# A graph layer with gathered rows: tiles of 128 edges, an unrolled loop, packed loads and a store in four parts

## The edit

- Tiles hold 128 edges and groups 512, so there are 157 tiles in 40 groups, and the last group has one tile of 32 edges. Nodes are cut into ten chunks of 128, the last with 98 rows.
- The loop over pairs is unrolled in every engine's program, inside the loop over passes.
- Inputs are packed on the host: `lin1` with `x` transposed, destinations with edge lengths, the weights, the biases. All source indices come in one load ahead of the loop.
- `xf` is stored in four transfers, each behind the copy that it needs, and the output in four as well.
- The rings are eight groups deep for gathered rows and four pairs deep for edge attributes (two before). The first edges are loaded inside the loop. Indices are no longer loaded in it.
- `x` and the node weights are loaded within the loop at pair 4, and `x` plus the bias is computed at pair 6.
- One `hit` and one `onehot` instruction cover a pair instead of a group, and the empty first scatter falls away.
- The destinations by group are loaded first on ScalarE's queue, and their minimum and maximum are computed ahead of the clamped lengths.

```diff
-TILE = 125
+TILE = 128
+TILES = -(-EDGES // TILE)
 ...
+EDGE_SLOTS = 4
+GATHER_SLOTS = 8
+MESSAGE_SLOTS = 4
...
         @block.sync
-            sp.dma_start(xT_sb[:, :], xT).then_inc(x_loaded, 16)
-            sp.dma_start(lin1_sb[:, :], lin1_w).then_inc(x_loaded, 16)
-            sp.dma_start(dist[:, :], weightT).then_inc(tables_loaded, 16)
-            sp.dma_start(dstg_i[:, :], dst_groups).then_inc(tables_loaded, 16)
-            sp.dma_start(dst_i[:, :, :].rearrange("p g t -> p (g t)"), dstT).then_inc(tables_loaded, 16)
...
-            sp.wait_ge(xf_copied, 3)
-            sp.dma_start(xf_dram.rearrange("(c p) f -> p c f", p=TILE), xf_sb[:, :, :]).then_inc(xf_stored, 16)
-            sp.dma_start(x_sb[:, :, :], x_nodes.rearrange("(c p) f -> p c f", p=TILE)).then_inc(late_loaded, 16)
-            sp.dma_start(lin2_sb[:, :], lin2_w).then_inc(late_loaded, 16)
...
+            sp.dma_start(lin1_xT_sb[:, 0:x_split], lin1_xT[:, 0:x_split]).then_inc(x_first_loaded, 16)
+            sp.dma_start(lin1_xT_sb[:, x_split:FEAT + NODES], lin1_xT[:, x_split:FEAT + NODES])\
+                .then_inc(x_second_loaded, 16)
+            sp.dma_start(tables[:, :, :], edge_tables).then_inc(tables_loaded, 16)
+            sp.dma_start(src_idx[:, :], srcT).then_inc(src_loaded, 16)
+
+            xf_rows = xf_dram[0:FULL_CHUNKS * TILE, :].rearrange("(c p) f -> p c f", p=TILE)
+            for k, (c0, c1) in enumerate(chunk_cuts):
+                sp.wait_ge(xf_copied, k + 1)
+                full = min(c1, FULL_CHUNKS)
+                sp.dma_start(xf_rows[:, c0:full, :], xf_sb[:, c0:full, :]).then_inc(xf_stored, 16)
+            sp.dma_start(xf_dram[FULL_CHUNKS * TILE:NODES, :], xf_sb[0:REST, FULL_CHUNKS, :]).then_inc(xf_stored, 16)
+
+            sp.wait_ge(passes_ready, 1)
...
+                for k in range(PAIRS):
+
+                    sp.wait_ge(l1_done, r * GROUPS + 2 * k + 2)
+                    for b in range(2):
+                        n = edges_of(2 * k + b)
+                        sp.dma_start(edge_in[b * ODD_BASE:b * ODD_BASE + EDGE_FEAT, k % EDGE_SLOTS, 0:n],
+                                     edge_attrT[k, b, :, 0:n]).then_inc(edge_loaded[k % EDGE_SLOTS], 16)
+                    if k == EDGE_SLOTS:
+
+                        sp.dma_start(x_sb[:, 0:FULL_CHUNKS, :],
+                                     x_nodes[0:FULL_CHUNKS * TILE, :].rearrange("(c p) f -> p c f", p=TILE))\
+                            .then_inc(late_loaded, 16)
...
         @block.gpsimd
-            pool.wait_ge(xf_stored, 16)
-            pool.wait_ge(plan_ready, 1)
+            pool.wait_ge(passes_ready, 1)
             passes = pool.value_load(passes_i[0:1, 0:1], min_val=1, max_val=MAX_PASSES)
+            pool.wait_ge(src_loaded, 16)
+            pool.wait_ge(xf_stored, 64)
             with pool.Fori(0, passes) as r:
...
+                for g in range(GROUPS):
+                    pool.wait_ge(message_done, r * GROUPS + g + 1)
+                    pool.sem_inc(group_begun, 1)
+                    for t in range(tiles_of(g)):
+                        tile = g * TILES_PER_GROUP + t
+                        nc.gpsimd.indirect_dma_start(
+                            out=gathered[0:rows_of(g), g % GATHER_SLOTS, t, :], out_offset=None, in_=xf_dram[:, :],
+                            in_offset=bass.IndirectOffsetOnAxis(ap=src_idx[0:rows_of(g), tile:tile + 1], axis=0),
+                        ).then_inc(gather_landed[g % GATHER_SLOTS], 16)
...
```

More of the change, by code:

```diff
@@ L31, with edges_of, tiles_of, rows_of @@
 ODD_BASE = 64
-def gnn_layer(nc, xT, x_nodes, srcT, dstT, dst_groups, weightT, edge_attrT,
-              f_w0, f_b0, f_w1, f_b1, f_w2, f_b2, f_w3, f_b3, lin1_w, lin2_w, lin2_b, lin_w, lin_b, out):
+EDGE_SLOTS = 4
+GATHER_SLOTS = 8
+MESSAGE_SLOTS = 4
+def edges_of(g):
+    return min(GROUP, EDGES - g * GROUP)
+def tiles_of(g):
+    return -(-edges_of(g) // TILE)
+def rows_of(g):
+    return min(TILE, edges_of(g))
+def gathers_before(g):
+    return sum(tiles_of(other) for other in range(g % GATHER_SLOTS, g + 1, GATHER_SLOTS))
+def gathers_a_pass(slot):
+    return gathers_before(GROUPS - GATHER_SLOTS + slot)
+def gnn_layer(nc, lin1_xT, x_nodes, srcT, edge_tables, dst_groups, edge_attrT, w_mlp, w_node, biases, row_biases, out):
     fp32 = mybir.dt.float32
@@ L48, in sem @@
             return ctx.enter_context(nc.semaphore(name))
-        xT_sb = sb("xT_sb", [FEAT, NODES])
+        lin1_xT_sb = sb("lin1_xT_sb", [FEAT, FEAT + NODES_PAD])
         x_sb = sb("x_sb", [TILE, NODE_CHUNKS, FEAT])
[L53 to L65, removed]
+        w_mlp_sb = sb("w_mlp_sb", [FEAT, 4, FEAT])
+        w_node_sb = sb("w_node_sb", [FEAT, 2, FEAT])
+        biases_sb = sb("biases_sb", [FEAT, 4])
+        row_biases_sb = sb("row_biases_sb", [TILE, 2, FEAT])
         xf_sb = sb("xf_sb", [TILE, NODE_CHUNKS, FEAT])
         xf_dram = nc.dram_tensor("xf_dram", [NODES, FEAT], fp32, kind="Internal").ap()
[L70 to L79, removed]
+        tables = sb("tables", [TILE, 2, TILES], int32)
+        dst_f = sb("dst_f", [TILE, TILES])
+        dst_rel = sb("dst_rel", [TILE, TILES])
+        clamped = sb("clamped", [TILE, TILES])
+        cosine = sb("cosine", [TILE, TILES])
+        inside = sb("inside", [TILE, TILES])
+        not_above = sb("not_above", [TILE, TILES])
+        half_cos = sb("half_cos", [TILE, TILES])
+        cut = sb("cut", [TILE, TILES])
         half_pi = sb("half_pi", [TILE, 1])
@@ L139, in gnn_layer @@
         out_bank = (ps4[0], ps4[1], ps23[1])
-        x_loaded = sem("x_loaded")
+        w0_even = w_mlp_sb[0:EDGE_FEAT, 0, :]
+        w0_odd = w_mlp_sb[ODD_BASE:ODD_BASE + EDGE_FEAT, 0, :]
+        w0 = (w0_even, w0_odd)
+        lin1_sb = lin1_xT_sb[:, 0:FEAT]
+        xT_sb = lin1_xT_sb[:, FEAT:FEAT + NODES_PAD]
+        x_split = FEAT + 4 * TILE
+        x_first_loaded = sem("x_first_loaded")
+        x_second_loaded = sem("x_second_loaded")
+        pad_zeroed = sem("pad_zeroed")
+        groups_loaded = sem("groups_loaded")
         tables_loaded = sem("tables_loaded")
+        src_loaded = sem("src_loaded")
         w_loaded = sem("w_loaded")
         late_loaded = sem("late_loaded")
-        edge_loaded = [sem("edge_loaded_even"), sem("edge_loaded_odd")]
-        src_loaded = [sem("src_loaded_even"), sem("src_loaded_odd")]
+        edge_loaded = [sem(f"edge_loaded_{s}") for s in range(EDGE_SLOTS)]
         xf_product = sem("xf_product")
@@ L169, in gnn_layer @@
         message_done = sem("message_done")
+        group_begun = sem("group_begun")
         scatter_done = sem("scatter_done")
         agg_added = sem("agg_added")
-        gather_landed = [sem(f"gather_landed_{b}") for b in range(GROUPS_PER_TURN)]
-        group_begun = sem("group_begun")
+        gather_landed = [sem(f"gather_landed_{s}") for s in range(GATHER_SLOTS)]
         node2_done = sem("node2_done")
@@ L239, in _ @@
[L239 to L247, removed]
+                for k in range(PAIRS):
[8 more added lines that the diff above has]
+                            .then_inc(late_loaded, 16)
+                        sp.dma_start(x_sb[0:REST, FULL_CHUNKS, :], x_nodes[FULL_CHUNKS * TILE:NODES, :])\
+                            .then_inc(late_loaded, 16)
+                        sp.dma_start(w_node_sb[:, :, :], w_node).then_inc(late_loaded, 16)
@@ L248, in _ @@
+            out_rows = out[0:FULL_CHUNKS * TILE, :].rearrange("(c p) f -> p c f", p=TILE)
+            for k, (c0, c1) in enumerate(chunk_cuts):
+                sp.wait_ge(normed_done, k + 1)
+                full = min(c1, FULL_CHUNKS)
+                sp.dma_start(out_rows[:, c0:full, :], normed[:, c0:full, :]).then_inc(out_stored, 16)
+            sp.dma_start(out[FULL_CHUNKS * TILE:NODES, :], normed[0:REST, FULL_CHUNKS, :]).then_inc(out_stored, 16)
+            sp.wait_ge(out_stored, 64)
         @block.gpsimd
@@ L306, in _, with layer1 @@
-            for b in range(2):
-                act.wait_ge(l1_done, b + 1)
-                gelu(h1[:, b, :], ps1[b][:, 0:GROUP], b0_sb, act1_done)
-            act.wait_ge(plan_ready, 1)
+                    nc.scalar.activation(out_ap, in_ap, GELU, bias=biases_sb[:, layer:layer + 1]).then_inc(done, 1)
+            act.wait_ge(w_loaded, 48)
+            act.wait_ge(passes_ready, 1)
             passes = act.value_load(passes_i[0:1, 0:1], min_val=1, max_val=MAX_PASSES)
-            with act.Fori(0, passes * TURNS) as before:
-                for q in range(PAIRS_PER_TURN):
-                    g = before * GROUPS_PER_TURN + 2 * q
+            with act.Fori(0, passes) as r:
+                def layer1(k):
@@ L314, in _ @@
                     for b in range(2):
-                        act.wait_ge(l2_done, g + b + 1)
-                        gelu(h2[:, b, :], ps23[b][:, 0:GROUP], b1_sb, act2_done)
+                        g = 2 * k + b
+                        n = edges_of(g)
+                        act.wait_ge(l1_done, r * GROUPS + l1_credit + g + 1)
```

(138 more changed lines are left out.)

248 lines of the change are left out of this document (80 added, 168 removed).

## The computation

```python
C = 0.5 * (jnp.cos(edge_length * (PI / CUTOFF)) + 1.0)
C = C * ((edge_length <= CUTOFF) & (edge_length >= 0.0)).astype(x.dtype)
h = gelu_gt2(edge_attr @ f_w0 + f_b0)      # 20000 x 50 -> 128
h = gelu_gt2(h @ f_w1 + f_b1)
h = gelu_gt2(h @ f_w2 + f_b2)
h = gelu_gt2(h @ f_w3 + f_b3)
W = h * C[:, None]
xf = x @ lin1_w                            # 1250 x 128
msg = xf[src] * W
agg = jax.ops.segment_sum(msg, dst, num_segments=N)
out = gelu_gt2(agg @ lin2_w + lin2_b) @ lin_w + lin_b
x = _layernorm(x + out, axis=-1)
```

## Baseline

| | before |
|---|---|
| median of 3 runs | 250.71 us (250.05 to 250.8) |
| profiled execution, its own time | 251.53 us |
| its span | 249.6 us |
| TensorE busy | 188.6 us (76%) |
| GpSimd busy | 156.0 us (62%) |
| VectorE busy | 113.1 us (45%) |
| ScalarE busy | 109.6 us (44%) |
| chain that ended last | GpSimd 49%, issue 25%, SyncE's queue 6%, TensorE 5%, DMA 5%, VectorE 4% |

### Profiler output for the unedited kernel

The page is one execution under the profiler, slowest core; times in us unless marked ns, Lnnn a source line. Parts: engine busy times, 40 slices in busy tenths (PEclk is TensorE's granted clock), DMA queues, the critical chain, the costliest instruction groups (busy, mean ns, idle before and its releaser), DMA issues.

```text
span 249.6 us, 3616 instructions
## 1 busy us (share of the span) xinstructions
PE 188.6 (76%) x948; PEld 117.4 (47%) x948; DVE 113.1 (45%) x269; ACT 109.6 (44%) x175; POOL 156.0 (62%) x168
## 2 busy tenths in 40 slices
PE   2646499989798798877978959879889797756700
PEld 2523276646364365454644536445546364444600
DVE  4561064453464444534535346444453464433381
ACT  1353156555355364453645535536456354440500
POOL 2005777777777777777777777777777777750000
PEclk9959589999999999999999999999999999995785
DMA  5335322332322323223233232232332322310002
GB/s 148 101 105 130 105 77 53 85 85 53 85 63 74 85 53 85 58 69 85 53 85 85 53 85 54 84 85 53 85 83 55 85 55 82 87 42 1 0 16 86
DMA packets 16854, 18.19 MB, mean 73 GB/s; under 512 B 6906, under 2 KB 14164, under 8 KB 16852
## 3 DMA queue, kind: packets, MB, share of 16 engines
q0 software_dynamic: 5120, 10.50, 16.5%
q1 hardware_dynamic: 10618, 7.35, 10.1%
q10 hardware_dynamic: 1114, 0.31, 0.6%
HBM read 16.87 MB, written 1.28 MB: 73 GB/s over the span
## 4 chain that ended last, share of the span: by engine, by line
POOL 49%; issue 25%; SPq 6%; PE 5%; DMA 5%; DVE 4%; POOLq 1%; ACT 1%; DVEq 0%
POOL gathered L272 49%; DMA dst_i<-in_dstT 2%; SPq L214 2%; SPq L213 2%; DMA edge_in<-in_edge_attrT 2%; DMA gathered<-xf_dram,src_idx 1%; PE ps_even L414 1%; DVE normed L556 1%; DVE stats L547 1%; PE ps_even L358 1%; PE ps_even L398 1%; PE ps_agg_odd L364 1%; PE ps_odd L414 1%; DVE resid L543 1%; PE ps_even L419 1%
## 5 line engine op out<-in xcount | busy, mean ns | idle before, releaser
L272 POOL DMA_INDIRECT gathered<-xf_dram,src_idx x160 | 154.2, 964 | 66.2 <-issue 65.9
L302 ACT ACTIVATE h<-ps_even,b_sb 128x500 f32<-128x500 f32 x61 | 41.0, 672 | 56.4 <-PE ps_odd L358 35.0
L302 ACT ACTIVATE h<-ps_odd,b_sb 128x500 f32<-128x500 f32 x61 | 41.0, 672 | 33.4 <-PE ps_odd L387 32.5
L358 PE MATMUL ps_even<-edge_in,w_sb 50*128 50x500 f32 x42 | 24.0, 653 | 25.8 <-DMA edge_in<-in_edge_attrT 25.8
L524 DVE TENSOR_TENSOR message<-h,gathered 125x512 f32<-125x512 f32 x40 | 27.6, 691 | 31.9 <-DMA gathered<-xf_dram,src_idx 31.7
L516 DVE TENSOR_TENSOR pre<-ps_even,b_sb 125x512 f32<-125x512 f32 x20 | 13.8, 691 | 43.4 <-PE ps_even L398 43.4
L364 PEld LDWEIGHTS ps_agg_odd<-onehot,message 125*128 125x128 f32 x168 | 21.4, 198 | 24.1 <-DVE message L524 20.6
L300 ACT ACTIVATE h<-pre 125x512 f32<-125x512 f32 x40 | 25.2, 630 | 17.1 <-DVE pre L516 17.1
L364 PE MATMUL ps_agg_odd<-onehot,message 125*128 125x64 f32 x168 | 23.8, 286 | 8.9 <-DVE message L524 8.7
L398 PEld LDWEIGHTS ps_even<-w_sb,h 128*125 128x125 f32 x160 | 19.8, 194 | 15.5 <-issue 14.0
L364 PEld LDWEIGHTS ps_agg_even<-onehot,message 125*128 125x128 f32 x168 | 20.8, 192 | 12.7 <-DVE message L524 10.1
(11 more groups left out here) (78 smaller groups left out, 126.7 us busy)
## 6 DMA issues: line engine op xcount, KB each, us to landing
edge_in<-in_edge_attrT SPq DMA_DIRECT2D x42, 97.7 KB
gathered<-xf_dram,src_idx POOLq DMA_INDIRECT x160, 2.5
xT_sb<-in_xT SPq DMA_DIRECT2D x1, 625.0 KB, 3.5
xf_dram<-xf_sb SPq DMA_DIRECT2D x1, 625.0 KB
x_sb<-in_x_nodes SPq DMA_DIRECT2D x1, 625.0 KB
out<-normed SPq DMA_DIRECT2D x2, 312.5 KB
src_idx<-in_srcT SPq DMA_DIRECT2D x22, 4.0 KB
lin_sb<-in_lin_w SPq DMA_DIRECT2D x3, 64.0 KB, 3.4
```

Of the source, the lines that this page charges most:

```text
L272: nc.gpsimd.indirect_dma_start(out=gathered[:, b, t, :], out_offset=None, in_=xf_dram[:, :], in_offset=bass.IndirectOffsetOnAxis(ap=src_id ...
L302: nc.scalar.activation(out_ap, in_ap, GELU, bias=bias[:, 0:1]).then_inc(done, 1)
L358: nc.tensor.matmul(ps1[b][:, 0:GROUP], w0_sb[rows, :], edge_in[rows, q, :], start=True, stop=True).then_inc(l1_done, 1)
```

## On the chip

Change in run time: -4.9%.

The kernel after takes 239.14 us (median of 10 runs, 237.63 to 239.81), the kernel before beside it 250.93 us (249.68 to 253.15). The ratio is 0.951, with a 95% interval from 0.947 to 0.955; 11.8 us less by the medians. Ratios here compare only the executions of each kernel that count as fast, so they can differ slightly from the quotient of the medians.

The account below looks back on a forecast made before the run. The prediction took GpSimd's gathers to set the end: 250.7 us less 3.8 for fewer gathers, 5.9 for an earlier start and 2.5 at the end gave 238.5 us, 8 times in 10 between 234.5 and 243.5.

Parts of the forecast that it names:

- GpSimd's chain of gathers: Whole loop: 160 gathers on GpSimd, 964 ns each, set the end at 1.257 us apiece; TensorE and VectorE wait for them.
- the bigger ring, the earlier edge loads and the unrolled loop: Engines beside GpSimd in the loop: these take waits off engines that already keep up; nothing counted.
- The start: Ahead of the gathers: first gather at 14.5 us instead of 20.36, by estimate, 5.9 us less.
- packed tables: Setup before the first gather: input tables packed, one part of the 5.9 us, with no size of its own.
- the cut of the store behind the copies: Store of xf: four parts, two out before the last copy; part of the 5.9 us, no own size.
- the late loads leaving the store's queue: Queue of the xf store: loads moved off it no longer delay the store; part of the 5.9 us, no own size.
- The count of gathers: Gather loop: 157 gathers of the same form instead of 160, at 1.257 us each, 3.8 us less.
- longer gathers: Gather loop: unrolled program or deeper edge loads stretch each to 1.34 us, costing 13 us, time 251.5; slower had chance 0.05.
- The end: From the last gather to the span's end: a short last group and smaller output stores give back about 2.5 us.
- four smaller stores: Output after the last normalization, where 5.9 us pass: part of the 2.5 us, no own size.
- The short last group: Stage behind the last gather: a last group of one short tile, part of the 2.5 us, no own size.

## Looking back

### Why the prediction was near the time, and where its steps failed

The main cause of the 11.8 us is that the first gather starts at 12.48 us instead of 20.36, and the largest part of that is the store of xf: sent in one piece, 128 rows landed 3.8 us after their issue where 125 rows took 7.6. Nearly 160 gathers then follow one another with 0.3 us between them, as before, so most of what the start gains reaches the end. The forecast was 238.5 us and the time was 239.14, but that it came so near is in part luck: terms of the sum were off in both directions and made up for each other.

- **What bounds the kernel held for the gathers, but not to the end.** The prediction took GpSimd's chain of gathers as what sets the end, and it is 59% of the chain after. It counted nothing for the bigger ring, the earlier edge loads and the unrolled loop, as the engines beside GpSimd "already keep up". That held in one of two traces of the kernel after, and in one of three variants of it that were run. The earlier edge loads took TensorE's waits for edges from 25.8 us between first and last gather to 4.7, all of that at the first pair, and its busy time there rose from 167.8 of 201.2 us to 183.7 of 198.7. But its mean granted clock fell from 0.98 to 0.90. In the second trace, taken later (its execution took 240.41 us), TensorE fell to half its clock at the last pair but one and the last pair was late, so the stage behind the gathers shrank by 2.0 us where it had shrunk by 5.2. For the gathers themselves nothing was indeed to be counted for the unrolling and the bigger ring: without VectorE's stalls, told below, the step from one gather to the next is 1.251 us before and after alike.
- **The start: 5.9 us forecast, 7.9 us measured, and largely for another reason.** The prediction put it on packed tables, on the cut of the store behind the copies and on the late loads leaving the store's queue. In the kernel after with the late loads put back behind the stores, the first gather still started at 12.39 us and the time was 237.51 us: that part of the step was wrong. With the store put back in one piece, the first gather came at 13.96 us: the cut is worth 1.5 us. The largest part is one the prediction didn't see, the change from 125 to 128 rows. The kernel before, with its stores cut into 112 and 13 rows, kept 0.85 of the DMA engines busy during the store instead of 0.35, started gathering 3.25 us sooner (0.36 of it because its store left earlier) and took 245.61 us instead of 249.52. Along the path to the first gather, the kernel after with its store in one piece differs from the kernel before in three places: its store leaves at 9.02 us instead of 10.58, because the setup runs earlier (1.6 us); it lands 3.8 us after that instead of 7.6 (3.8 us); and the first gather follows 1.1 us later instead of 2.2 (1.0 us, of which 0.8 are shown by the kernel before with the pass count taken into GpSimd's register ahead of the wait). With the 1.5 us of the cut these are the 7.9 us. These gains have a condition that no run takes alone: the pass count, which GpSimd needs first, was ready at 14.6 us in the kernel before and at 10.3 in the kernel after.
- **The count of gathers: 3.8 us forecast, 2.5 and 1.1 us measured.** Three gathers fewer are worth 3.8 us, but the step from one gather's start to the next grew. From the first to the last of 160 gathers are 159 steps, so it was 201.18 / 159 = 1.265 us before (the prediction divided by 160 and had 1.257), and after it is 198.71 / 156 = 1.274 and, in the second trace, 200.04 / 156 = 1.282. The prediction named longer gathers as the way to be slower, from the unrolled program or the edge loads. What stretches them is VectorE: a gather that starts while it works on two SBUF operands waits until it has finished. With one operand of the message product in PSUM, the stretches under that product went from 2.8 us to none and the step to 1.267. Such stalls came to 2.3 us before and to 3.5 and 4.8 us in the two traces after, and without them the step is 1.251 us in all three. The residual's sum, moved into the loop, brought 0.88 us of them. Why the rest grew is not shown: a mask for a pair now takes 0.69 us in one instruction, where one for a group took 0.42, but a variant of the kernel before, with only the register load moved, had 4.0 us of stalls too.
- **The end: 2.5 us forecast, 5.2 and 2.0 us measured.** From the last normalization's start to the end passed 3.0 us in both traces of after instead of 5.9. The prediction put this on four smaller stores, but the rows count here too: with stores of 112 and 13 rows in the kernel before, it was 3.9 us. The short last group brought the node stage 1.5 us nearer to the last gather in the first trace, and in the second, with TensorE late, it was 2.0 us farther away.

### What to carry to other kernels

Look at how many DMA engines a transfer keeps busy, in the DMA share of a window inside it: here 125 rows used a third of them, and 112 or 128 nearly all. Where one engine's unbroken chain sets the end, count what starts it and what stretches each link, before anything that only helps engines beside it. Here VectorE's instructions with an operand in PSUM left GpSimd's gathers alone; those with two SBUF operands held up the gathers that started under them, and are best made short or put where no gather starts.

### What the runs showed of the hardware that had not been expected

- A store of 1,250 pieces of 512 bytes moved at 207 pieces per us from 125 rows (0.35 of the DMA engines busy) and at about 530 per us from 128 (0.95).
- A gather of 0.94 us took up to 1.82 us when a VectorE sum of two SBUF operands (1.48 us) was running as it started. Under the bias add (0.69 us), which reads PSUM, it took 0.94. In all 113 gathers that took over 0.05 us too long, in eight traces of both kernels and their variants, the extra time was what was left of the VectorE instruction less 0.12 to 0.13 us.
- TensorE's granted clock in the loop was lower with less waiting (0.90 against 0.98): it ran ahead, waited for a gather, and got 1.2 GHz for the next 10 us (window from 201 to 211 us of the second trace, after 2.3 us of work in 5).
